# Writing padded filter rows once per token block in place of eight larger pieces

### What does this kernel compute?

```python
xn = layernorm(x)
q_in = silu(causal_dwconv(xn @ Wq, wq_conv))
k_in = silu(causal_dwconv(xn @ Wk, wk_conv))
v_in = silu(causal_dwconv(xn @ Wv, wv_conv))
beta = sigmoid(xn @ Wb)
delta_out = delta_rule_chunkwise(q_in, k_in, v_in, beta)   # chunks of 32 tokens
local_long  = causal_dwconv(v_in, fir_long)     # 64 taps per channel
local_short = causal_dwconv(v_in, fir_short)    # 5 taps per channel
# the four branches are mixed by learned gates, normalised and projected;
# a feed-forward gate multiplies the result, which is added to x
```

### What does the change do?

One store per block, issued behind the block's `diag_d` stores, writes copy number `n` of the row of all 256 channels; there are as many blocks as copies (32). Before, a piece wrote all 32 copies of 32 channels.

```diff
+    assert NST == BLK
     pad_d = dram("pad_d", (D, BLK, PAD))
...
-            def store_pad(piece):
-
-                if piece == 0:
+            def store_pad(X):
+
+                n, b, u = X
+                if isinstance(n, int) and n == 0:
                     sp.wait_ge(pad_in, 16 * 2 * CD)
-                c, rows = piece // 4, slice(piece % 4 * BLK, piece % 4 * BLK + BLK)
-                sp.dma_start(pad_d[c * P + piece % 4 * BLK:c * P + piece % 4 * BLK + BLK],
-                             pad[rows, c:c + 1, :].broadcast_to([BLK, BLK, PAD])).then_inc(pad_out, 16)
+                sp.dma_start(pad_d.rearrange("(c p) r t -> p r c t", p=P)[:, bass.ds(n, 1)].rearrange("p a c t -> p (a c) t"),
+                             pad[:, :, :]).then_inc(pad_out, 16)
...
                     store_diag(here)
-                pieces = {1: 0, 2: 1, 3: 2, NST - 6: 3, NST - 5: 4, NST - 4: 5, NST - 3: 6, NST - 2: 7}
-                if isinstance(X[0], int) and X[0] in pieces:
-                    store_pad(pieces[X[0]])
+                if here:
+                    store_pad(here)
...
-            sp.wait_ge(pad_out, 16 * 8)
+            sp.wait_ge(pad_out, 16 * NST)
```

### Where does the old version spend its time?

One profiled execution on the slowest core, in us unless ns is written; L12 is line 12 of the kernel. 1 busy time (PEld: TensorE's weight loads), 2 busy tenths in 40 slices (PEclk: granted clock), 3 DMA queues, 4 the chain that ended last, 5 costly groups with the idle time before them and its releaser, 6 DMA issues.

```text
span 2649.2 us, 77710 instructions
## 1 busy us (share of the span) xinstructions
PE 2376.3 (90%) x24868; PEld 1792.0 (68%) x24868; DVE 2122.6 (80%) x5766; ACT 1546.3 (58%) x4005; POOL 1770.7 (67%) x1494
## 2 busy tenths in 40 slices
PE   7999999991566775999999999999999999999996
PEld 3555555541556674788777777777777787777784
DVE  7899999985999994477788777778788878877773
ACT  5788888871233341456656666566556665666652
POOL 3455555445888860377777777777777777777775
PEclk9999999995778896599999999999999999999996
DMA  4855555678877765133444344444444444434441
GB/s 133 246 178 201 191 177 199 189 233 240 219 203 216 210 203 138 49 91 97 107 113 103 96 102 113 106 102 98 108 113 98 100 103 113 104 97 100 113 98 32
DMA packets 643187, 366.31 MB, mean 138 GB/s; under 512 B 425305, under 2 KB 600098, under 8 KB 636962
## 3 DMA queue, kind: packets, MB, share of 16 engines
q1 hardware_dynamic: 613554, 306.34, 43.9%
q10 hardware_dynamic: 22704, 34.75, 4.0%
q0 software_dynamic: 6848, 24.24, 3.2%
HBM read 220.26 MB, written 144.97 MB: 138 GB/s over the span
## 4 chain that ended last, share of the span: by engine, by line
PE 21%; issue 19%; POOL 15%; DVE 3%; ACT 1%; POOLq 1%; SPq 0%; DMA 0%; DVEq 0%; ACTq 0%
PE rec_bank L2040 3%; POOL roots L1381 3%; PE rec_bank L1948 2%; PE rec_bank L2007 2%; POOL roots L1392 2%; POOL rms L1375 2%; PE rec_bank L2092 2%; PE rec_bank L2068 1%; PE rec_bank L2083 1%; POOL og L1425 1%; POOL roots L1429 1%; PE rec_bank L2029 1%; POOL mixed L1420 1%; PE rec_bank L1989 1%; PE rec_bank L2019 1%
## 5 line engine op out<-in xcount | busy, mean ns | idle before, releaser
L406 DVE SCALAR_TENSOR_TENSOR acc<-pre,taps,acc 128x512 f32<-128x512 f32 x576 | 396.8, 746 | 43.9 <-ACT acc L509 43.9
L617 PE MATMUL bank<-xnT,w_qkv 128*128 128x512 f32 x768 | 362.3, 608 | 12.9 <-ACT xnT L497 11.5
L942 PE MATMUL mix_bank<-chan,toep 64*64 64x128 f32 x2048 | 152.8, 308 | 155.7 <-DMA toep<-pad_d 83.6
L1429 POOL TENSOR_TENSOR roots<-ssq,half_exp 128x24 f32<-128x24 f32 x64 | 266.7, 4167 | 23.1 <-DVE ssq L1551 23.1
L332 POOL TENSOR_TENSOR sq<-qkvT 128x1024 f32<-128x1024 f32 x32 | 60.3, 1885 | 283.7 <-ACT qkvT L520 283.7
L942 PEld LDWEIGHTS mix_bank<-chan,toep 64*64 64x64 f32 x2048 | 136.4, 155 | 164.3 <-issue 164.3
L1397 POOL TENSOR_TENSOR prob<-e_base,logit 128x8 f32<-128x8 f32 x64 | 104.7, 1636 | 212.7 <-DVE logit L1649 212.7
L617 PEld LDWEIGHTS bank<-xnT,w_qkv 128*128 128x128 f32 x768 | 136.6, 191 | 147.6 <-issue 123.0
L877 ACT ACTIVATE chan<-time_buf 128x512 f32<-128x512 f32 x64 | 70.3, 1106 | 254.8 <-PE mix_bank L956 182.5
L1797 ACT ACTIVATE gram<-rec_bank 128x192 f32<-128x192 f32 x256 | 70.6, 328 | 217.2 <-PE rec_bank L1948 217.2
L2007 PEld LDWEIGHTS rec_bank<-resid,inv 64*64 64x64 f32 x2048 | 143.7, 139 | 79.1 <-issue 79.1
(11 more groups left out here) (219 smaller groups left out, 6976.0 us busy)
## 6 DMA issues: line engine op xcount, KB each, us to landing
qkT_d<-qkvT SPq DMA_DIRECT2D x32, 1024.0 KB, 4.3
toep<-pad_d SPq DMA_DIRECT2D x256, 128.0 KB, 2.9
qkT<-qkT_d SPq DMA_DIRECT2D x64, 512.0 KB, 3.7
xin<-in_x POOLq DMA_DIRECT2D x32, 512.0 KB, 4.3
xnT_d<-xnT SPq DMA_DIRECT2D x32, 512.0 KB, 3.6
v_d<-v_tok SPq DMA_DIRECT2D x32, 512.0 KB, 2.9
k_d<-k_tok SPq DMA_DIRECT2D x32, 512.0 KB, 3.8
s_d<-short ACTq DMA_DIRECT2D x16, 1024.0 KB, 5.1
```

The lines of the kernel that those rows point to most:

```text
L406: dve.scalar_tensor_tensor(acc[u][:, m, :], pre[u][:, m, j:j + ST], taps[:, m, j:j + 1], acc[u][:, m, :], ALU.mult, ALU.add).then_inc(tap_ ...
L617: ins = pe.matmul(proj_bank[m % 2][:, :], w_qkv[:, c, m * P:(m + 1) * P], xnT[u][:, c, :], start=(c == 0), stop=(c == CD - 1))
L942: last = [pe.matmul(made[rows, c * NT:(c + 1) * NT], toep[u][rows, c, kind, 0:HC], chan[u][rows, c, :], start=(c == 0), stop=False, skip_g ...
L1429: pool.tensor_tensor(roots[:, 0:3, :], ssq[:, 0:3, :], half_exp[:, 0:3, :], ALU.pow)\
```

### How fast was the old version?

| what | value |
|---|---|
| time, median of 3 runs | 2641.45 us (2637.74 to 2652.82) |
| the profiled execution's own time | 2651.02 us |
| its span | 2649.2 us |
| projection stage | from 0 to about 626 us |
| TensorE, VectorE busy, whole span | 2376.3 us, 2122.6 us |
| `qkT_d` stores, 32 of 1024 KB | 4.3 us from issue to landing (median) |
| `pad_d` stores, 8 of 1280 KB | 9.4 us from issue to landing (median) |
| first and last `pad_d` store issued | 65.2 us, 595.2 us |
| first Toeplitz load issued | 626.4 us |

### What was predicted before the run?

It took VectorE together with TensorE to bound the projection stage, with DMA having room. From 2641 us it removed 8 us of stalls and added 1 us for late transfers, giving 2634 us, range 2621 to 2648.

### Did it help?

Change in run time: -0.36%.

Over 20 runs each the changed kernel takes 2631.3 us (median, 2621.58 to 2651.58) and the kernel before 2639.81 us (2631.92 to 2652.82). The ratio is 0.9964 with a 95% interval of 0.9946 to 0.9981: faster, by 8.5 us or 0.36%, a small gain but one clear of the interval. The one profiled execution of after has a span of 2627.1 us against 2649.2 us, a difference of 22.1 us; what goes beyond the gain lies in the third stage, shown at the end.

The account below looks back on a forecast made before the run.

Parts of the forecast that it names:

- the two bounding engines: Projection stage: VectorE busy 309.05 and TensorE 322.64 of 329.60 us in blocks without a padded-row store; large stores make them wait.
- the early loss: Two stretches behind early large stores: VectorE's busy time falls below its quiet rate, 3.8 + 1.2 = 5 us lost.
- the quiet blocks: Projection blocks without a large store, counted as 26; a small store in each was to leave gaps in the DMA queues.
- a loss of 3 to 6 us: Near the projection stage's end: late loss from large stores, set at this size because the last blocks have less VectorE work.
- two single waits: Near the projection stage's end: VectorE waits 5.4 us for ScalarE's accumulators, TensorE 4.2 us on its own instruction issue.
- raise their share of a block by 0.14: Projection stage: a 320 KB store takes about 2.6 us, lifting the DMA share of an 18 us block to 0.72.
- 1 us for a late transfer or a store in the last block: Added cost: last block's value and key stores queue behind a small store, plus an occasional late transfer; say 1 us.
- Its way to the slower side: Each of 26 quiet blocks loses 1 us, 26 against 8 gained, giving 2659 us; slower by over 0.5%: chance 0.09.

### Why was the prediction right?

**The main cause.** The gain of 8.5 us comes from TensorE waiting less for its own instructions, which are fetched by DMA and came late behind the large stores, in the blocks of 512 tokens at both ends of the projection stage, where its program is straight-line. That stage ends at 618.2 us in place of 626.4. Its stops on its own issue sum to 3.8 us in place of 10.6. In block 3 TensorE had stood still for 1.99 us in the middle of 128 independent products, then ran part of the next ones at the lower clock level (four took 3.21 us, not 1.98), and the block took 21.7 us; now it takes 17.9 us without a stop. Three facts show that it is code, not data, that came late. With the same eight stores of 1280 KB ("pieces") moved to blocks where TensorE runs a loop, the queues were as full (84% of the DMA engines' time for the data queue), the key store landed in 10.1 us, and none of blocks 5 to 25, which hold them, took longer than 18.03 us. With TensorE's program written out, so that it fetches new code in the same blocks (11 code transfers in 130 us, where the loop has none), stops of 0.8 to 2.5 us came back and the stage ended 8.8 us later. With sixteen pieces in place of eight, writing out the program alone cost 13.4 us of the whole time. And each of the 34 stops of 0.5 us or more in the seven profiled executions ended 1.0 to 1.6 us after a code transfer had landed; the one that came late for block 3 landed at 95.38 us, and the stop ended at 96.74.

The page "Runtime: NRT & Kernel Launch" of the Trainium skill, section "Instruction fetch mechanics", says that instructions are streamed in blocks of 16 KiB over a DMA queue of the sequencer's own, and that the cost of crossing from one block to the next is mostly hidden. The first half agrees with the code queue's row (11 packets, 0.18 MB, so 16 KB each). The second holds here for most of the 19 code transfers of the stage, but not for all: TensorE stopped behind four of them before, for up to 4.16 us, and behind two after. The same section says that kernels prefer full unrolling where possible; here the stage with the written-out program ended 2.9 us later with small stores and 20.4 us later with sixteen large ones.

**What the forecast had right.** It said 2634 us, with 2621 to 2648 as its range; 2631.3 us was measured. That is 7 us less than the 2641 it started from, against 8.5 us measured. It took the large stores to make the two bounding engines wait, and read the early loss from VectorE's busy time as 5 us (measured 5.2). It took the recurrence as untouched, and said that the gaps between stores would leave the quiet blocks alone: they step by 17.94 and 17.99 us in both kernels.

**Where it had luck.** For the last six blocks it took a loss of 3 to 6 us from two single waits, of 5.4 us on VectorE and 4.2 us on TensorE, and let most of it go. The 3.4 us gained there lie in that range, but not because the stalls went: TensorE's last two stops sum to 7.2 us before and still to 3.8 us after.

**What it had wrong.** The forecast let each small store take 2.6 us of the DMA engines and so raise their share of a block by 0.14, to 0.72. The share rose by 0.04, from 0.58 to 0.62, which is 0.7 us of an 18 us block (an estimate from these shares). The 2.6 us came from a piece's time from issue to landing, 10.2 us for 1280 KB in a crowd; that time holds the other transfers in flight too and is no measure of what a transfer takes of the engines. A small store in the loop did land in 2.3 us, but beside others.

It added 1 us for a late transfer or a store in the last block. Little of it is seen: from the last block's `diag_d` stores to the end of the stage it is 15.1 us after and 14.8 us before. The 5.2 + 3.4 us read from the times between blocks already hold that.

It did not say why TensorE waits on its own issue. It noted the 4.2 us stop and the full queues side by side, without the link between them, the late code. Its way to the slower side was a loss of 1 us in each of 26 quiet blocks, through a late buffer or a late fetch. There are 24 blocks without a large store, 22 of them in the loop, so that sum would be 2657 us and not 2659. It did not come: buffers and input loads that were late cost the loop's blocks nothing even with sixteen large stores in them (17.93 to 18.01 us a block), and the loop fetches no code.

**What stays open.** Stops in straight-line code do not need one of these large stores. With eight pieces in the middle and TensorE's program written out TensorE stood still for 1.95 us at 115.65 us, before the first piece was issued, and with sixteen pieces in the loop for 1.65 us in block 29, long after the last. The changed kernel itself still stops for 1.10 and 2.67 us. These stops too ended 1.0 to 1.6 us after a code transfer had landed. The kernel's other stores were in flight there, but which of them, or what else, made the code late was not tried. So the pieces make the stops longer and more frequent; they are not their only source. The whole times of the kernels with large pieces in the loop (ratios 0.9986 and 0.9996) sit above what their stage ends of 617.4 and 620.7 us would give (about 0.9966 and 0.998), inside their intervals. With sixteen pieces, writing out the program moved the stage end by 20.4 us and the median by 13.4 us. Whether something in the later stages takes some of it back was not separated from scatter. Each stage end is that of one profiled execution.

### What carries over to other kernels?

In this kernel the same bytes cost time or not by when they were in flight. Put a large store where the engine that sets the pace runs a loop, or cut it so that the queues have gaps, and keep it away from straight-line prologues and epilogues, where code has to be fetched. The first was seen in the end of the stage alone (617.4 us against 626.4), the second in the whole time too. The mark in a profile is idle time put down to "issue" in the middle of a run of equal instructions with no wait between them, on the bounding engine, while an instruction queue has rows in the DMA view. Full queues and landing times doubled from 4 to 8 or 9 us are by themselves no loss: look whether the time from block to block changes.

### What did the runs show of the hardware?

In each of 34 stops of 0.5 us or more TensorE went on 1.0 to 1.6 us after a transfer of its code had landed.

In the kernel before, TensorE's granted clock was 0.61 from 97.3 to 100.4 us, just behind a stop of 1.99 us, while a stop of 3.07 us that ended at 570.6 us was followed by full clock (1.00 up to 574.0 us). So the price of a stop differs by 1.2 us for reasons that these rows do not show.

The scatter of the whole time is larger than the effect: the 20 executions of the changed kernel go from 2621.58 us, at a mean granted clock of 0.944, to 2651.58 us, at 0.933. In the two profiled executions the difference lies in how long the lower clock level lasts at the start of the recurrence, the last stage. From 1080 to 1140 us the execution before (first row) had a granted clock of 0.57, near the lower of the two levels, and the one after (second row) 0.92, although TensorE counts as busy in both:

```profile
1080.00:1140.00 60.00, 59.10 (x374) 47.27 (x376) 30.59 (x94) 25.52 (x80) 25.47 (x17) 0.57 0.27 58
```

```profile
1080.00:1140.00 60.00, 57.66 (x541) 46.55 (x540) 47.23 (x149) 35.35 (x114) 40.88 (x30) 0.92 0.34 80
```

At 0.57 TensorE did 374 products in 60 us, at 0.92 it did 541. From the recurrence's first TensorE instruction to the end of the span it is 1614.4 us before and 1600.3 us after, the 14.1 us by which the two profiled spans differ beyond the 8.0 us that the change had brought by then. Two single profiles would have credited the change with more than twice its gain.
